# Writing the slot table in the attention phase: indirect DMAs sent in waited pairs

**Profile.** One profiled execution on the slowest core, in us unless ns is written; L12 is line 12 of the kernel. 1 busy time (PEld: TensorE's weight loads), 2 busy tenths in 40 slices (PEclk: granted clock), 3 DMA queues, 4 the chain that ended last, 5 costly groups with the idle time before them and its releaser, 6 DMA issues. The chain is left out here.

```text
span 3187.6 us, 68238 instructions
## 1 busy us (share of the span) xinstructions
PE 2939.9 (92%) x25886; PEld 2845.1 (89%) x25887; DVE 1414.1 (44%) x3386; ACT 1202.5 (38%) x2383; POOL 1175.1 (37%) x1520
## 2 busy tenths in 40 slices
PE   4429999999999999988999993999999999999998
PEld 4429999999999999986888882999999999999998
DVE  7623434343434343435777772434434343434343
ACT  1213434343434343433444441434434343434343
POOL 4753333333333333330123125333333333343433
PEclk7559999999999999998999996999999999999999
DMA  8423131322212121111211103213132213222211
GB/s 263 126 56 69 30 69 30 69 56 43 69 30 69 30 69 30 30 30 41 68 42 55 55 28 95 66 28 71 27 72 63 36 26 72 66 33 66 33 26 30
DMA packets 153036, 180.48 MB, mean 57 GB/s; under 512 B 22064, under 2 KB 126768, under 8 KB 152944
## 3 DMA queue, kind: packets, MB, share of 16 engines
q0 software_dynamic: 61376, 72.67, 14.2%
q1 hardware_dynamic: 73824, 88.72, 8.9%
q10 hardware_dynamic: 17744, 17.89, 1.7%
HBM read 107.84 MB, written 71.37 MB: 56 GB/s over the span
## 5 line engine op out<-in xcount | busy, mean ns | idle before, releaser
L975 DVE TENSOR_TENSOR e_hid<-e_ps,e_gate 128x512 f32<-128x512 f32 x540 | 373.0, 691 | 1049.7 <-ACT e_gate L935 1049.7
L81 PE MATMUL e_ps<-e_xT_hi,c_wa_hi 128*128 128x256 f32 x2144 | 607.9, 284 | 3.9 <-DVE e_xT_lo L969 3.0
L81 PE MATMUL e_ps<-e_xT_hi,e_wb_hi 128*128 128x256 f32 x2176 | 609.4, 280 | 0.0
L82 PE MATMUL e_ps<-e_xT_lo,e_wb_hi 128*128 128x256 f32 x2176 | 609.0, 280 | 0.0
L83 PE MATMUL e_ps<-e_xT_hi,e_wb_lo 128*128 128x256 f32 x2176 | 608.9, 280 | 0.0
L82 PE MATMUL e_ps<-e_xT_lo,c_wa_hi 128*128 128x256 f32 x2144 | 607.5, 283 | 0.0
L83 PE MATMUL e_ps<-e_xT_hi,c_wa_lo 128*128 128x256 f32 x2144 | 603.8, 282 | 0.0
L979 DVE TENSOR_TENSOR e_h_lo<-e_hid,e_h_hi 128x512 fp32r<-128x512 f32 x540 | 374.0, 693 | 377.0 <-ACT e_h_hi L937 377.0
L935 ACT ACTIVATE e_gate<-e_ps 128x512 f32<-128x512 f32 x540 | 322.3, 597 | 544.5 <-PE e_ps L83 544.0
L937 ACT ACTIVATE e_h_hi<-e_hid 128x512 fp32r<-128x512 f32 x540 | 341.4, 632 | 421.2 <-DVE e_hid L975 421.2
L813 POOL DMA_INDIRECT x<-e_yrow,e_y_token x140 | 225.6, 1611 | 654.3 <-ACT e_yrow L948 631.3
(11 more groups left out here) (232 smaller groups left out, 5210.1 us busy)
## 6 DMA issues: line engine op xcount, KB each, us to landing
raw<-w SPq DMA_DIRECT2D x204, 256.0 KB
r_xin<-x SPq DMA_DIRECT2D x8, 1024.0 KB, 6.8
x<-r_xin ACTq DMA_DIRECT2D x8, 1024.0 KB, 4.6
normed_rows<-r_xn ACTq DMA_DIRECT2D x8, 1024.0 KB, 6.3
mi_x<-x SPq DMA_DIRECT2D x8, 1024.0 KB, 8.3
out<-mi_x SPq DMA_DIRECT2D x8, 1024.0 KB, 5.3
normed_rows<-mi_xn SPq DMA_DIRECT2D x8, 1024.0 KB
e_xrow<-normed_rows,e_token POOLq DMA_INDIRECT x274, 3.0
```

The lines of the kernel that those rows point to most:

```text
L81: pe.matmul(out, a[0], b[0], start=first, stop=False)
L82: pe.matmul(out, a[0], b[1], start=False, stop=False)
L975: dve.tensor_tensor(hid[:, j % 2, :], ps3[j % 2][:], gate[:, j % 2, :], ALU.mult).then_inc(hid_ready, 1)
```

**Old kernel.**

- median of 3 runs: 3188.73 us (3188.38 to 3190.11)
- the profiled execution, its own time: 3189.31 us
- its span: 3187.6 us
- granted TensorE clock, mean: 0.96
- TensorE busy (matmul): 2939.9 us, 92%
- VectorE busy: 1414.1 us, 44%
- ScalarE busy: 1202.5 us, 38%
- GpSimd busy: 1175.1 us, 37%

**Task.**

```python
x = L0_attn_X                                   # 4 x 2048 tokens of 256
x = x + 0.5 * _L0_ffn_ref(_layernorm(x), Wr, W1, W3, W2)
x = x + _L0_attn_ref(_layernorm(x), Wq, Wk, Wv, Wc, Ltri)
x = x + 0.5 * _L0_ffn_ref(_layernorm(x), Wr, W1, W3, W2)

# in _L0_ffn_ref: 8 experts, 2 for each token, cap = 2560 positions each
top_v, top_i = jax.lax.top_k(logits, K)
...
oh = experts[:, None] == jnp.arange(E)[None, :]
pos = jnp.sum(jnp.cumsum(oh.astype(jnp.int32), axis=0) * oh, axis=-1) - 1
kept = pos < cap
xe = jnp.zeros((E, cap + 1, D), x.dtype).at[experts, pos_safe].set(xf[tokens])[:, :cap]
h = jax.nn.silu(jnp.einsum('ecd,edf->ecf', xe, W1)) * jnp.einsum('ecd,edf->ecf', xe, W3)
ye = jnp.einsum('ecf,efd->ecd', h, W2)
```

**Patch.** The attention phase's GpSimd loop calls a new function, `enter_in_pairs`, in the place of `enter`. It sends the same 16 indirect DMAs from the same buffers in the same order; ahead of each chunk's two sends it waits until the semaphore of the buffer shows that all earlier sends from this buffer have landed. The routing phase still calls `enter`.

```diff
+    def enter_in_pairs(self, pool, g, b, entered):
+
+        wait_alone(pool, self.entry_ready, g + 1, self.k.passed)
+        for c in range(self.n):
+            wait(pool, self.entered[b], entered + 16 * TOPK * c)
+            for j in range(TOPK):
+                pool.indirect_dma_start(
+                    self.table, bass.IndirectOffsetOnAxis(ap=self.entry_at[b][:, c, j:j + 1], axis=0),
+                    self.entry[b][:, c, j, :], None,
+                    bounds_check=SLOTS - 1, oob_is_err=False).then_inc(self.entered[b], 16)
...
                 for g in range(MGS):
-                    r.enter(pool, g, g % 2)
+                    r.enter_in_pairs(pool, g, g % 2, 16 * MG * TOPK * (g // 2))
                 for b in range(2):
                     pool.wait_ge(r.entered[b], 16 * MG * TOPK * (MGS // 2))
```

**Effect.** The kernel needs nearly the same time, 0.48% more.

The changed kernel took 3204.66 us, the median of 8 runs (3201.65 to 3205.68), beside 3188.79 us for the kernel before (8 runs, 3187.79 to 3190.11): 15.9 us more, a ratio of 1.0048 with a 95% interval of 1.0037 to 1.0059. The profiled execution took 3206.88 us, with a span of 3205.2 us where it was 3187.6.

The account below looks back on a forecast made before the run. TensorE was taken to set the pace in the steady attention phase, GpSimd's sends at its end. The last group's sends ending at 1981.4 instead of 1965.83 us add 15.5 to 3188.7: about 3204 us, range 3196 to 3213.

Parts of the forecast that it names:

- Waits in the steady part are hidden: Mid attention phase: TensorE sets the pace, GpSimd has some 40 us to spare per group, so each pair's wait is hidden.
- The last group's sends lie on the path: End of attention phase: TensorE idles 39.76 us, so GpSimd's whole tail counts, and the change adds seven waits there.
- A wait costs 2.5 us: Estimated cost of each wait for a pair, so a pair takes 4.76 us where it took 2.57.
- The lower bound, 1.9 us: Low figure for a wait: a gather lands 3.0 us after its issue of 1.06 us, which leaves 1.9.
- The group before makes the last one late: Seventh group's sends in pairs end at 1945.5 us, so the last group starts at 1945.8 instead of 1943.66.
- The odd gap of 2.26 us is hidden: The gap after the last group's first send was taken as hidden in the estimate of its paired sends.
- The clock costs nothing more: TensorE's clock in the gap at the phase's end is already 0.50, so a longer gap costs no more of it.
- The strongest case against: Small writes land within the 0.30 us between sends, waits cost nothing, time 3189 us; chance of within 0.2% was 0.06.

**Why the prediction was right, and which of its terms were off.**

The change made the kernel 15.9 us slower (3204.66 us where it took 3188.79; ratio 1.0048, 1.0037 to 1.0059). The main cause: at the end of the attention phase only GpSimd works, sending the last group's sixteen indirect DMAs, and there each wait for a pair just sent puts 1.91 us of idling in the place of a gap of 0.30 us: 1.1 us until the last send has landed, and 0.8 until the next one starts. With the waits in the last group alone the kernel took 11.8 us more than before; with the waits in the first six of the eight groups alone it took 1.0001 of the time before, though GpSimd waited 123.5 us for landings in them. The rest of the loss comes from the group before the last, whose sends in pairs end so late that the last group, counted from when its places are ready, starts 4.7 us later than before.

- *Waits in the steady part are hidden.* Right, as far as the times tell. TensorE is busy 59.65 of 60 us in mid-phase, before and after. GpSimd's sends take 20.2 us of each 60 before and up to 45.3 us after (in the second group, 1612.89 to 1658.18 us), so there is room left.
- *The last group's sends lie on the path.* Right. They take 22.2 us before and 33.2 us after, with TensorE idle 39.76 and then 55.77 us.
- *A wait costs 2.5 us.* Too much: it is 1.91 us where no other transfer runs, 2.22 once. The prediction had taken the step from the last send to the next phase, 3.01 us, as an upper bound, and leant towards it. That step was 3.01 us after the change too, 1.1 us more than a wait within the group. The lower bound, 1.9 us, came out right by luck: it took the 3.0 us in which a gather lands, less its issue. A write to the table lands sooner, 1.1 us after the end of its send; but GpSimd then needs 0.8 us to go on, which the bound left out. The seven waits idled 13.7 us where 17.5 was forecast.
- *The group before makes the last one late.* The mechanism was right, the size was not: 2.1 us was forecast (1945.8 instead of 1943.66) and 4.7 was measured. The prediction used one cost, 2.5 us, for all waits. But 1 MB stores go out while the seventh group is sent, and GpSimd idled 5.64 and 4.61 us before two of its pairs. With one of these stores left out, the gap beside it fell from 5.64 to 1.90 us, the late start from 4.7 to 1.1 us, and the kernel took 12.0 us more than before instead of 15.9. With 1.91 us for every wait, the prediction's own sum would have no late start at all.
- *The odd gap of 2.26 us is hidden.* This is the pause after the last group's first send in the kernel before. The prediction let it shrink to the usual 0.30 us, for which it gave no reason. It stayed, with 1.68 us, inside the last group's first pair, where there is no wait: 1.4 us more than forecast. With it, the last group's sends grew by 11.0 us where the prediction's numbers make it 13.4 (35.6 us from first to last send, less 22.2).
- *The clock costs nothing more.* Right as far as the traces go: the granted clock is 0.50 in the hole before and after, 0.58 in the 10 us after TensorE starts again and 1.00 in the next 10 in both, and the last phase took 1218.8 us before and 1217.9 after.

So the mechanism was right, and that the forecast of 3204 us met the time so closely was luck: errors of some 2.5 us each way cancelled. In the quiet tail the waits were 3.8 us cheaper than taken and the odd gap 1.4 us dearer; beside the stores the waits were dearer, and the last group started 2.6 us later than forecast. With the true 1.91 us in all its waits the prediction's own sum gives some 3198 us.

The strongest case against, that the writes land within the gap of 0.30 us anyway, fell: they land 1.1 us after the end of the send. That a wait instruction as such costs time fell too: with as many waits, each for the pair before the newest, the kernel took 1.0004 (0.9995 to 1.0014) of the time before. Of the Trainium skill, DMA: Bandwidth & Descriptors (section Anatomy of one DMA) gives a DMA sent by GpSimd a fixed cost of about 2 us, most of it the confirmation that the data has arrived. The 2.1 us of these traces from the start of a send to its landing, the same for one send in flight as for two, agree in size; what they consist of no run here shows.

What stays open: in the two profiled executions the stretch from the first places to the last takes 392.0 us before and 393.0 after, and it was 392.4 us with the waits in the first six groups alone. It is 392.1 us both with the waits in the last group alone and with one pair left in flight, and 393.2 us with a wait before every send. The order speaks for waits that cost up to a microsecond there, but each is a single execution, and the times of the kernel before themselves spread over 9 us (3183.66 to 3192.34), so it isn't settled.

**What to carry to other kernels.**

A wait for a transfer just sent costs the rest of its landing and the time to go on after it; a wait for the one before that cost nothing here, with the same number of instructions. Before pricing such waits, find where nothing runs beside them: 123.5 us of waiting in mid-phase cost nothing that the times can tell, while 11.6 us more of idling in the last group alone made the kernel 11.8 us longer. And price a landing at the place where it happens: beside the large stores the idling before a pair was 4.5 and 5.6 us here instead of 1.9.

**What the runs showed of the hardware that was not expected.**

- A landing depends on what else is moved. Indirect writes of 128 rows of 8 bytes held GpSimd 1.9 us with nothing beside them (a landing 2.1 us after the send's start), and up to 7.3 us in mid-phase (7.5 with the waits in the first six groups alone). The gap of 7.3 us stands before a send at 1591.27 us, just after a 1 MB store and a 1 MB load had been issued (1580.85 and 1581.28); that the load does as the store does, no run tests. Beside two 1 MB stores of another queue GpSimd went on 6.6 and 6.7 us after the store's issue.
- A small write that is in flight beside a 1 MB store of another queue tends to land right behind it: 0.2 us in ten of 15 stores, in the run with a wait before every send. Leaving one store out brought the gap beside it from 5.64 to 1.90 us. Of the Trainium skill, DMA: Bandwidth & Descriptors (section Queues, rings and completion order) says that an engine takes turns between its queues, packet by packet. By that alone these few small writes would be served early in the store; the landings behind the store show that this didn't keep the delay short. What part of it is the writing and what the confirmation, the traces don't tell.
- Once in the last group GpSimd paused for about 2 us between two sends with nothing to wait for, in each kernel: 2.26 us after the first send in the kernel before, 1.68 us after the first in the changed one. With a wait before every send, a gap of 4.62 us stands after the last group's first send, though that send landed 2.1 us after its start. The cause is not known.
